# Written-out steps, shorter GpSimd chains, and the high fp16 part of the row projections made by ScalarE

## The chip, the cores and the metric

One core of one Trainium2 chip. The metric is the device time of one execution in microseconds (us), median over the runs. The five engines are TensorE (PE in the profile; PEld is its weight load), VectorE (DVE), ScalarE (ACT), GpSimd (POOL) and SyncE (SP), which here only issues DMAs. Each engine works its own queue in order and waits on semaphores for the others.

## The reference

The input is 64 sequences of 64 rows of 256 features, fp32, and a second input of the same shape. Three post-norm layers follow one another:

- `x = layernorm(x + attention(x))`: 16 heads of 16, two input layernorms (for q and for k, v), a rotary step whose radius is the norm of the row of x, a layernorm of each head of q and k, causal softmax over 64 keys, output projection.
- `x = layernorm(x + xattn(x, ctx))`: each sequence is read the other way, 256 positions of 64 features; 8 heads of 8, a band of 64 on either side, softmax, output projection, relu times the second input, one more projection (bias `b_ct`).
- `x = layernorm(x + ffn(x))`: ternary quantised weights, silu(gate) * up with 1024 hidden features, RMS norm, down projection.

## The kernel before, in words

**Tiles and stages.** 4096 rows are cut into 32 tiles of 128 rows (two sequences). A software pipeline of seven stages A, E, M, P, O, C, D works on seven neighbouring tiles at once: A is the attention's projections and rotary step, E the rest of attention and the first half of the row projections, M the second half, P and O the banded attention, C the feed-forward layer, D the last norm. `steps` (L85) runs 38 steps. Steps 0 to 8 are written out, steps 9 to 29 are a hardware loop of seven turns with three steps each, steps 30 to 37 are written out again. In the loop the semaphore values are computed from the loop's register, and `hold` (L136) adds, behind a wait for such a value, an increment of a semaphore that nobody waits for.

**Order of the work.** Each step has 16 slots, k = 0 to 15. For each engine the order inside a step is written by hand, as a list of `if k == ...` in that engine's block. There is no scheduler: what stands ahead in an engine's list is ahead in its queue. In every slot TensorE makes one pair of score products (`scores`, L362, for the exponentials), one pair for the row maxima (`max_scores`, L375), ScalarE one exponential (`exp`, L682), VectorE one maximum (`unit_max`, L981), and GpSimd in every other slot the band selection (`select`, L787).

**Row projections.** `m_project` (L504) makes, in four parts, q (parts 0, 1) and k (parts 2, 3) of the banded attention: four matmuls into PSUM bank G7 (parts 0, 1, 2) or G5 (part 3). The products that follow take fp16 pairs, a high part and a remainder, so `m_rows` (L1063) of VectorE writes `high = (proj + bias) * low_mask` in fp16 (L1073) and then `rows = (proj + bias) - high` (L1076). Parts 0 and 1 belong to tile E in slots 14 and 15, parts 2 and 3 to tile M in slots 0 and 1 of the next step. `m_project` of part 2 waits for the rows of part 1; part 3 waits until ScalarE has emptied bank G5, which holds the transposed q and k of tile E's attention: in slot 0 ScalarE writes qT (L707) and four copies kT (L710) from there. In slot 1 it writes xnT (L715), the transposed normalised rows of tile A, for which the attention projection `a_project_qk` (L419, matmuls on L423) in slot 2 waits.

**Norms.** A layernorm is `bn_stats` and `bn_aggr` on VectorE (`ln_stats`, L915), then GpSimd's `power` (L802): variance + eps (L805), to the power -0.5 (L807), then the application on VectorE (`ln_apply`, L920). `power_a` (L809) does this for the attention's input and also makes, in five small operations (L814 to L820) and one two-column power (L822), the norm of the row for the rotary step; `rotary_scale` (L846) multiplies with it (L848). `rotary_power` (L838) raises 4 x 8 columns to the power -0.5 in slots 8 to 11; between its parts 2 and 3 stands the inverse root of the RMS norm (L870, slot 10), for which ScalarE's hidden split (L757, slot 11) waits. `xres` (L865) is x1 plus the bias `b_ct`, so that one of the three x1 buffers comes free; VectorE adds it in `c_x2_residual` (L1104).

The transposes of the hidden split are L584, of attention's output L495, of xn L416.

Of the kernel before, what the change touches and what calls it, by code (L numbers as in the profile page):

```python
# [49 lines left out]
FILL = 9  # L50
UNROLL = 3
# [5 lines left out]
class Tile:  # L57


    def __init__(self, base, count=None):  # L60
        self.base, self.count = base, count
        self.buf = base % UNROLL
        self.first = count is None and base == 0

    def number(self):
        return self.base if self.count is None else self.count * UNROLL + self.base

    def at(self, per_tile, k):

        if self.count is None:  # L70
            return self.base * per_tile + k
        return self.count * (UNROLL * per_tile) + (self.base * per_tile + k)

    def dma(self, transfers):

        turn = self.base // UNROLL + 1
        if self.count is None:
            return turn * 16 * transfers
        return self.count * (16 * transfers) + turn * 16 * transfers

    def before(self, tiles=1):
        return Tile(self.base - tiles, self.count)


def steps(eng, step):  # L85


    def stages(base, count=None):
        tiles = []
        for lag in range(DEPTH):  # L90
            live = count is not None or 0 <= base - lag < TILES
            tiles.append(Tile(base - lag, count) if live else None)
        return tiles

    turns = (TILES - FILL - 1) // UNROLL
    for s in range(FILL):
        step(*stages(s))
    with eng.Fori(0, turns) as i:
        for u in range(UNROLL):
            step(*stages(FILL + u, i))  # L100
    for s in range(FILL + turns * UNROLL, TILES + DEPTH - 1):
        step(*stages(s))


def more(tile):

    return tile.count is not None or tile.base + 1 < TILES


def quantises(tile):  # L110

    return tile and tile.count is None and tile.base < WCHUNKS // 2
# [14 lines left out]
def build(nc, t):  # L127
    ctx = ExitStack()
    with ctx:
# [32 lines left out]
        bx_col = sb("bx_col", [128, 8])  # L162
# [6 lines left out]
        x1 = sb("x1", [128, 3, DIM])  # L169
# [497 lines left out]
        def _(act):  # L667
# [19 lines left out]
            def step(A, E, M, P, O, C, D):  # L687
# [10 lines left out]
                for k in range(UNITS):  # L698
# [4 lines left out]
                    if tile:  # L703
                        exp(tile, u)
# [595 lines left out]
```

## Time and profile before

| | us |
|---|---|
| median of 3 runs | 1507.0 |
| lowest and highest run | 1501.06, 1508.32 |
| the profiled execution: its own time | 1502.04 |
| its span from the first to the last instruction | 1500.0 |
| TensorE busy | 1226.9 (82%) |
| VectorE busy | 1048.9 (70%) |
| GpSimd busy | 940.4 (63%) |
| ScalarE busy | 685.8 (46%) |
| granted TensorE clock, mean | 0.843 of 2.4 GHz |

Busy is time in which an engine executes; an engine that waits for a semaphore is idle. The clock is either 1.00 (2.4 GHz) or 0.50 (1.2 GHz) in a short stretch, so a mean between them says how the two share it. In a line of a time line, the second number is the length; consecutive instructions of one form are merged, with their count behind x (the same in the stretches); the brackets give the engine's idle time ahead of it and what ended it.

### The profile page before, as it was taken

How to read it: one execution, taken by the hardware profiler on the slowest of the kernel's cores; microseconds unless marked ns; L12 is line 12 of the kernel's file. 1: busy time of each engine (PE TensorE's matmuls, PEld its weight loads, DVE VectorE, ACT ScalarE, POOL GpSimd, SP SyncE). 2: the span in 40 equal slices, each digit the busy share in tenths (PEclk: the TensorE clock that was granted, in tenths of full speed). 3: DMA queues.
4: the chain of work that ended last, by engine and by line, in shares of the span. 5: the costliest groups of instructions: out<-in, count | busy, mean ns of one | idle time of the engine just before them, and what ended most of it. 6: DMA issues, size and time to landing. Idle time of an engine off the chain costs nothing.

```text
span 1500.0 us, 31034 instructions
## 1 busy us (share of the span) xinstructions
PE 1226.9 (82%) x10456; PEld 709.4 (47%) x10456; DVE 1048.9 (70%) x2215; ACT 685.8 (46%) x1331; POOL 940.4 (63%) x1867
## 2 busy tenths in 40 slices
PE   2266888889988889888998888898897898888765
PEld 1144455555544555544555455555554555554332
DVE  2667667777777777677778777777777777766432
ACT  1222244554554545445545445545544544454442
POOL 2443567767766777677667677767776766754431
PEclk8665688888998899799889889989979988888775
DMA  5000000000000000000000000000000000000000
GB/s 162 15 5 7 12 12 13 16 16 16 17 16 6 18 16 16 14 16 16 16 18 16 9 14 16 16 14 16 16 17 17 16 16 9 9 9 9 11 5 7
DMA packets 26949, 25.65 MB, mean 17 GB/s; under 512 B 6160, under 2 KB 26000, under 8 KB 26768
## 3 DMA queue, kind: packets, MB, share of 16 engines
q1 hardware_dynamic: 26768, 23.37, 5.4%
q8 instruction: 97, 1.59, 0.4%
q14 instruction: 84, 0.69, 0.2%
HBM read 14.18 MB, written 4.19 MB: 12 GB/s over the span
## 4 chain that ended last, share of the span: by engine, by line
PE 45%; DVE 22%; POOL 13%; issue 12%; ACT 5%; SPq 1%; POOLq 0%; DVEq 0%; DMA 0%; ACTq 0%
PE ps L571 8%; PE ps L512 7%; PE ps L400 6%; POOL hsum L842 4%; PE ps L592 3%; DVE rowmax L984 3%; DVE high L1073 3%; ACT hsplit L757 2%; PE ps L423 2%; PE ps L486 2%; POOL prob L794 2%; POOL prob L797 2%; PE ps L455 2%; DVE prob_a L1036 2%; PE ps L436 2%
## 5 line engine op out<-in xcount | busy, mean ns | idle before, releaser
L684 ACT ACTIVATE prob<-ps 128x384 f32<-128x384 f32 x512 | 246.0, 489 | 238.8 <-PE ps L372 236.5
L984 DVE TENSOR_REDUCE rowmax<-ps 128x2 f32<-128x384 f32 x512 | 278.0, 549 | 57.3 <-PE ps L385 47.9
L842 POOL TENSOR_TENSOR hsum<-hsum,minus_half 128x8 f32<-128x8 f32 x128 | 211.4, 1662 | 124.6 <-DVE hsum L1025 124.6
L794 POOL TENSOR_SCALAR_AFFINE_SELECT prob<-prob 128x128 f32<-128x128 f32 (+1 forms) x512 | 186.4, 364 | 68.7 <-ACT prob L684 68.7
L797 POOL TENSOR_SCALAR_AFFINE_SELECT prob<-prob 128x256 f32<-128x256 f32 (+1 forms) x512 | 183.0, 357 | 0.0
L512 PE MATMUL ps<-x,wx_qk 128*128 128x256 f32 x512 | 159.4, 441 | 12.5 <-DVE q_rows L1076 11.7
L805 POOL TENSOR_SCALAR base<-mv 128x1 f32<-128x1 f32 x96 | 32.5, 338 | 217.5 <-DVE mv L918 216.0
L571 PE MATMUL ps<-wgu,xsplitT 128*128 128x512 bf16 x512 | 161.8, 473 | 7.2 <-DVE hid L1125 5.6
L383 PE MATMUL ps<-k_rows,q_rows 24*128 24x192 f16 x512 | 133.2, 265 | 31.2 <-DVE rowmax L984 30.3
L1073 DVE TENSOR_SCALAR high<-ps,bx_col 128x512 f16<-128x512 f32 x128 | 103.3, 807 | 76.2 <-PE ps L512 74.9
L400 PE MATMUL ps<-prob,v_pad 128*32 128x192 f32 x2048 | 138.8, 400 | 0.0
L370 PE MATMUL ps<-q_rows,k_rows 26*128 26x192 f16 x512 | 124.5, 263 | 13.6 <-issue 10.3
L385 PE MATMUL ps<-k_rows,q_rows 24*128 24x192 f16 x512 | 131.0, 261 | 0.0
L512 PEld LDWEIGHTS ps<-x,wx_qk 128*128 128x128 f32 x512 | 106.3, 223 | 37.9 <-DVE q_rows L1076 19.6
L372 PE MATMUL ps<-q_rows,k_rows 26*128 26x192 f16 x512 | 121.5, 256 | 0.0
L370 PEld LDWEIGHTS ps<-q_rows,k_rows 26*128 26x128 f16 x512 | 43.8, 92 | 141.3 <-issue 114.9
L690 ACT ACTIVATE headsT<-ps 128x512 f32<-128x512 f32 x64 | 38.2, 597 | 143.6 <-PE ps L400 143.3
L571 PEld LDWEIGHTS ps<-wgu,xsplitT 128*128 128x128 f16 x512 | 54.0, 115 | 98.4 <-issue 57.4
L584 PE MATMUL ps<-ident,hsplit 128*128 128x128 f16 x512 | 48.2, 250 | 49.6 <-DVE heads L1098 43.6
L400 PEld LDWEIGHTS ps<-prob,v_pad 128*32 128x32 f32 x2048 | 61.2, 125 | 53.7 <-issue 35.5
L1123 DVE SCALAR_TENSOR_TENSOR sg<-th,ps 128x512 f32<-128x512 f32 x64 | 43.7, 683 | 58.6 <-PE ps L571 58.6
L1136 DVE SCALAR_TENSOR_TENSOR hsplit<-hid,hss,hsplit 128x512 f16<-128x512 f32 x64 | 47.5, 743 | 46.7 <-ACT hsplit L757 46.7
(147 smaller groups left out, 2855.7 us busy)
## 6 DMA issues: line engine op xcount, KB each, us to landing
v_swap<-v_own SPq DMA_DIRECT2D x64, 68.0 KB, 2.1
xin<-in_x SPq DMA_DIRECT2D x32, 128.0 KB, 2.2
enc<-in_ctx SPq DMA_DIRECT2D x32, 128.0 KB, 2.2
out<-yout SPq DMA_DIRECT2D x32, 128.0 KB, 1.7
prob<-in_w_gu SPq DMA_DIRECT2D x4, 512.0 KB, 7.7
prob<-in_w_proj SPq DMA_DIRECT2D x2, 512.0 KB, 9.5
q_rows<-negmax SPq DMA_DIRECT2D x64, 8.0 KB
wqkv<-in_Wkv SPq DMA_DIRECT2D x1, 512.0 KB, 4.1
```

The costliest lines, as they stand in the source:

```text
L370: mm(ps[:, b, 0:QW], k_rows[q, tile.buf, ng, 0:128], q_rows[q, tile.buf, ng, 0:QW], start=True, stop=True)
L383: mm(ps[:, b, 0:QW], q_rows[q, tile.buf, ng, 0:128], k_rows[q, tile.buf, ng, 0:QW], start=True, stop=True)
L385: mm(ps[:, b, QW:2 * QW], q_rows[q, tile.buf, ng, 128:256], k_rows[q, tile.buf, ng, 64:256], start=True, stop=True).then_inc(S["mx"], 1)
L400: last = mm(out[:, cols[kb]], v_pad[:, tile.buf, kb, 4 * ng + hq, :], prob[:, 4 * ng + hq, kb, :], start=kb == 0, stop=kb == 1, skip_group ...
L512: last = mm(ps[:, G5 if part == 3 else G7, XT * n:XT * n + XT], wx_qk[:, part, n, :], x1[:, tile.buf, :], start=True, stop=True)
L571: last = mm(ps[:, b, :], xsplitT[:, i, :], wgu[:, i % 2, base + 512 * c:base + 512 * c + 512], start=i == 0, stop=i == 3)
L684: copy(prob[:, u, :, :].rearrange("p a b -> p (a b)"), ps[:, STB + u % 2, 0:2 * QW], ACT.Exp, scale=float(XD) ** -0.5).then_inc(S["exp"], 1)
L794: g.affine_select(out=lead, in_=lead, compare_op=ALU.is_ge, fill=0.0, base=BAND - 64 * kb, pattern=[[0, 2], [1, cut]], channel_multiplier=-1)
L797: last = g.affine_select(out=trail, in_=trail, compare_op=ALU.is_ge, fill=0.0, base=BAND + 64 * kb - cut, pattern=[[0, 2], [-1, QW - cut]] ...
L842: ins = g.tensor_tensor(hsum[:, 1, h], hsum[:, 0, h], minus_half[:, h], ALU.pow)
L984: v.tensor_reduce(rowmax[:, tile.buf, 8 * hq + 2 * ng:8 * hq + 2 * ng + 2], ps[:, MXB + u % 2, 0:2 * QW].rearrange("p (a b) -> p a b", a=2 ...
L1073: v.tensor_scalar(high[:, part % 2, :, :], proj, bias, bx_col[:, 6 + i:7 + i], ALU.add, ALU.mult).then_inc(S["rows_c"], 1)
```

## The change

- The loop is gone: all 38 steps are written out, waits are for constants, and `hold` with its semaphore is gone.
- `high` is made by ScalarE (`project_high`) as an Identity activation with scale and bias columns, four times a tile: parts 2 and 3 of tile M behind the exponentials of slots 0 and 1, parts 0 and 1 of tile E at the end of slots 14 and 15. VectorE's `m_rows` waits for it and makes the remainder alone.
- variance + eps moves from GpSimd to VectorE for all four norms. GpSimd's `power` is one operation.
- For the attention's input, VectorE computes mean squared + variance and its reciprocal behind the statistics, and scales it (`a_eps`) ahead of the normalised rows; the square root of the row's norm and GpSimd's rescaling of the 32 columns are gone, since the norm cancels in the layernorm of the heads but for its eps.
- `xres` is gone: x1 has four buffers, and the sum with the bias is one VectorE instruction.
- In slot 10 the inverse root stands ahead of `rotary_power`'s part instead of behind it.

```diff
-FILL = 9
-UNROLL = 3
+BUFS, X1_BUFS = 3, 4
...
-    turns = (TILES - FILL - 1) // UNROLL
-    for s in range(FILL):
-        step(*stages(s))
-    with eng.Fori(0, turns) as i:
-        for u in range(UNROLL):
-            step(*stages(FILL + u, i))
-    for s in range(FILL + turns * UNROLL, TILES + DEPTH - 1):
-        step(*stages(s))
+def steps(step):
+    for s in range(TILES + DEPTH - 1):
+        step(*(Tile(s - lag) if 0 <= s - lag < TILES else None for lag in range(DEPTH)))
...
-        def hold(eng, semaphore, value):
-            eng.wait_ge(semaphore, value)
-            if not isinstance(value, int):
-                eng.sem_inc(s_passed, 1)
...
 # ScalarE
+                def project_high(tile, part):
+                    i = part // 2
+                    act.wait_ge(S["proj_ps"], tile.at(4, part + 1))
+                    if part >= 2:
+                        act.wait_ge(S["rows"], tile.at(4, part - 1))
+                    elif tile.base:
+                        act.wait_ge(S["rows"], tile.before().at(4, part + 3))
+                    copy(high[:, part % 2, :, :], ps[:, G5 if part == 3 else G7, :].rearrange("p (n t) -> p n t", n=2),
+                         ACT.Identity, bias=bx_col[:, 8 + part:9 + part], scale=bx_col[:, 6 + i:7 + i]).then_inc(S["high"], 1)
+
...
                     if tile:
                         exp(tile, u)
+                    if k < 2 and M:
+                        project_high(M, 2 + k)
                     if k == 0 and E:
                         act.wait_ge(S["qkT_ps"], E.at(1, 1))
...
                         copy(zr[:, :], ps[:, G6, 0:256], ACT.Relu, bias=bx_col[:, 4:5]).then_inc(S["zr"], 1)
+                    if k >= 14 and E:
+                        project_high(E, k - 14)
...
 # GpSimd
-            def power(slot, tile, ready, eps, done):
-                hold(pool, S[ready], tile.at(1, 1))
-                g.tensor_scalar(base[:, slot, 0:1], mv[:, slot, 1:2], EPS, None, ALU.add).then_inc(S[eps], 1)
-                hold(pool, S[eps], tile.at(1, 1))
-                g.tensor_tensor(rstd[:, slot, 0:1], base[:, slot, 0:1], expo[:, 0:1], ALU.pow).then_inc(S[done], 1)
+            def power(slot, tile, ready, done):
+                pool.wait_ge(S[ready], tile.at(1, 1))
+                g.tensor_tensor(rstd[:, slot, :], base[:, slot, :], expo[:, :], ALU.pow).then_inc(S[done], 1)
...
-                    if k == 6 and O:
-                        if C:
-                            hold(pool, S["x2_c"], C.at(2, 1))
-                        g.tensor_scalar(xres[:, :], x1[:, O.buf, :], bx_col[:, 5:6], None, ALU.add).then_inc(S["xres"], 1)
+                    if k == 10 and C:
+                        pool.wait_ge(S["inv_base"], C.at(1, 1))
+                        g.tensor_tensor(hss[:, 3:4], hss[:, 2:3], expo[:, :], ALU.pow).then_inc(S["inv"], 1)
                     if 8 <= k < 12 and A:
                         rotary_power(k - 8)
...
                 def rotary_scale():
-                    hold(pool, S["pool_r"], A.at(2, 1))
-                    g.tensor_scalar(hsum[:, 1, :], hsum[:, 1, :], rstd[:, 0, 1:2], None, ALU.mult).then_inc(S["pool_r"], 1)
-                    hold(pool, S["pool_r"], A.at(2, 2))
+                    pool.wait_ge(S["pool_r"], A.at(1, 1))
...
 # VectorE
-                return v.bn_aggr(mv[:, slot, :], stat[:, slot, 0:6])
+                chain(v.bn_aggr(mv[:, slot, :], stat[:, slot, 0:6]))
+                return v.tensor_scalar(base[:, slot, :], mv[:, slot, 1:2], EPS, None, ALU.add)
...
             def a_stats(tile):
...
-                ln_stats(chain, 0, xin[:, tile.buf, :]).then_inc(S["a_mv"], 1)
+                ln_stats(chain, 0, xin[:, tile.buf, :]).then_inc(S["a_base"], 1)
+                mean, var = mv[:, 0, 0:1], mv[:, 0, 1:2]
+                chain(v.scalar_tensor_tensor(rot[:, 0:1], mean, mean, var, ALU.mult, ALU.add))
+                chain(v.reciprocal(rot[:, 1:2], rot[:, 0:1]))
                 chain.done()
+
+            def a_eps(tile):
+                v.tensor_scalar(rot[:, 2:3], rot[:, 1:2], 4 * EPS / DIM, 1e30, ALU.mult, ALU.min).then_inc(S["rot_eps"], 1)
...
-                    v.tensor_scalar(high[:, part % 2, :, :], proj, bias, bx_col[:, 6 + i:7 + i],
-                                    ALU.add, ALU.mult).then_inc(S["rows_c"], 1)
-                    hold(dve, S["rows_c"], tile.at(4, part + 1))
+                    dve.wait_ge(S["high"], tile.at(4, part + 1))
                     v.scalar_tensor_tensor(rows[:, tile.buf, g:4:2, :], proj, bias,
                                            high[:, part % 2, :, :], ALU.add, ALU.subtract).then_inc(S["rows"], 1)
...
-                    chain(v.tensor_tensor(y2[:, :], ps[:, G6, 0:256], xres[:, :], ALU.add))
+                    chain(v.scalar_tensor_tensor(y2[:, :], ps[:, G6, 0:256], bx_col[:, 5:6], x1[:, C.x1_buf, :], ALU.add, ALU.add))
```

## Rows read from the trace of the kernel before

**Rows 1.** The page: busy time by engine, and the chain that ended last.

```profile
PE 1226.9 (82%) x10456; PEld 709.4 (47%) x10456; DVE 1048.9 (70%) x2215; ACT 685.8 (46%) x1331; POOL 940.4 (63%) x1867
PE 45%; DVE 22%; POOL 13%; issue 12%; ACT 5%; SPq 1%; POOLq 0%; DVEq 0%; DMA 0%; ACTq 0%
```

**Rows 2.** Stretches: length, busy PE, PEld, DVE, ACT, POOL, then clock, DMA, GB/s.

```profile
392.30:1258.30 866.00, 757.52 (x6826) 442.47 (x6825) 652.21 (x1408) 437.16 (x861) 608.83 (x1219) 0.90 0.05 15
556.90:596.40 39.50, 35.57 (x327) 20.84 (x326) 31.00 (x69) 20.72 (x41) 29.05 (x59) 0.91 0.05 15
723.10:765.90 42.80, 37.85 (x326) 22.21 (x325) 31.04 (x69) 20.89 (x41) 29.06 (x59) 0.84 0.06 16
1258.30:1299.70 41.40, 36.62 (x327) 21.46 (x326) 31.32 (x68) 20.71 (x41) 29.23 (x58) 0.88 0.04 11
```

**Rows 3.** Time line of TensorE, 1289 to 1300: start, length, line, tiles, count.

```profile
1291.27 1.03 PE L512 MATMUL ps<-x,wx_qk 128*128 128x256 f32 x4
1293.99 1.13 PE L512 MATMUL ps<-x,wx_qk 128*128 128x256 f32 x4 [0.40 <-DVE q_rows L1076]
1295.64 1.13 PE L512 MATMUL ps<-x,wx_qk 128*128 128x256 f32 x4
1296.97 1.98 PE L423 MATMUL ps<-wqkv,xnT 128*128 128x512 f32 x4
```

**Rows 4.** Time line of ScalarE over the same border of two steps.

```profile
1293.20 0.56 ACT L707 ACTIVATE qT<-ps,lncol 128x256 f32<-128x256 f32 x1
1293.66 1.92 ACT L710 ACTIVATE kT<-ps,kgain 128x256 f32<-128x256 f32 x4
1295.83 0.41 ACT L715 ACTIVATE xnT<-ps 128x256 f32<-128x256 f32 x1
```

**Rows 5.** Groups by line (busy, mean ns | idle before); one VectorE start.

```profile
L690 ACT ACTIVATE headsT<-ps 128x512 f32<-128x512 f32 x64 | 38.2, 597 | 143.6 <-PE ps L400 143.3
L707 ACT ACTIVATE qT<-ps,lncol 128x256 f32<-128x256 f32 x32 | 18.1, 564 | 44.1 <-PE ps L443 42.1
L715 ACT ACTIVATE xnT<-ps 128x256 f32<-128x256 f32 x32 | 12.4, 386 | 3.8 <-PE ps L416 3.3
L1044 DVE RECIPROCAL arec<-ps 128x16 f32<-128x16 f32 x32 | 7.8, 244 | 12.4 <-PE ps L486 12.4
L1130 DVE TENSOR_SCALAR hss<-hss 128x1 f32<-128x1 f32 x32 | 4.6, 145 | 3.9 <-ACT sq_junk L749 3.9
L1073 DVE TENSOR_SCALAR high<-ps,bx_col 128x512 f16<-128x512 f32 x128 | 103.3, 807 | 76.2 <-PE ps L512 74.9 <-DVE y L1107 1.2
...
1299.70 0.68 DVE L1001 TENSOR_TENSOR qk<-ps,qkv_bias 128x512 f32<-128x512 f32 x1
```

**Rows 6.** Time line of TensorE, step 1258 to 1300: its largest gap.

```profile
1282.64 0.61 PE L584 MATMUL ps<-ident,hsplit 128*128 128x128 f16 x8 [2.23 <-DVE heads L1098]
```

**Rows 7.** Group of the rotary powers; then the time line ahead of that gap.

```profile
L842 POOL TENSOR_TENSOR hsum<-hsum,minus_half 128x8 f32<-128x8 f32 x128 | 211.4, 1662 | 124.6 <-DVE hsum L1025 124.6
...
1276.37 0.26 DVE L1044 RECIPROCAL arec<-ps 128x16 f32<-128x16 f32 x1
...
1278.93 0.49 ACT L684 ACTIVATE prob<-ps 128x384 f32<-128x384 f32 x1
1279.42 0.55 POOL L870 TENSOR_TENSOR hss<-hss,expo 128x1 f32<-128x1 f32 x1
1280.01 1.15 ACT L757 ACTIVATE hsplit<-hid,hss 128x1024 f16<-128x1024 f32 x1 [0.59 <-POOL hss L870]
```

**Rows 8.** Waits of TensorE; part 2 behind a jump back; two short stretches.

```profile
PE ps L370 <- issue: 10.3, 6, 2.1
...
758.94 1.69 PE L512 MATMUL ps<-x,wx_qk 128*128 128x256 f32 x4
...
759.30:762.50 3.20, 3.20 (x13) 1.97 (x12) 2.21 (x4) 2.67 (x6) 0.88 (x3) 0.50 0.02 5
1284.90:1288.10 3.20, 3.20 (x16) 2.62 (x14) 1.34 (x3) 2.53 (x4) 3.11 (x8) 0.50 0.00 0
```

More of the change, by code:

```diff
@@ L57, with __init__ @@
 class Tile:
[L60 to L66, printed above, removed]
+    def __init__(self, base):
+        self.base = base
+        self.buf = base % BUFS
+        self.x1_buf = base % X1_BUFS
+        self.first = base == 0
     def at(self, per_tile, k):
-        if self.count is None:
-            return self.base * per_tile + k
-        return self.count * (UNROLL * per_tile) + (self.base * per_tile + k)
+        return self.base * per_tile + k
     def dma(self, transfers):
[L76 to L79, printed above, removed]
+        return (self.base // BUFS + 1) * 16 * transfers
     def before(self, tiles=1):
[L82 to L93, printed above, removed]
-    turns = (TILES - FILL - 1) // UNROLL
-    for s in range(FILL):
-        step(*stages(s))
-    with eng.Fori(0, turns) as i:
-        for u in range(UNROLL):
-            step(*stages(FILL + u, i))
-    for s in range(FILL + turns * UNROLL, TILES + DEPTH - 1):
-        step(*stages(s))
+        return Tile(self.base - tiles)
+def steps(step):
+    for s in range(TILES + DEPTH - 1):
+        step(*(Tile(s - lag) if 0 <= s - lag < TILES else None for lag in range(DEPTH)))
 def more(tile):
-    return tile.count is not None or tile.base + 1 < TILES
+    return tile.base + 1 < TILES
 def quantises(tile):
-    return tile and tile.count is None and tile.base < WCHUNKS // 2
+    return tile and tile.base < WCHUNKS // 2
 def unit_of(slot, lag, this, last):
@@ L271, in _ @@
         def _(sp):
[L272 removed]
+            rows = lambda dram, tile: dram[tile.base * ROWS:(tile.base + 1) * ROWS, :]
             def load_x(tile):
@@ L326, in step @@
                 if D:
-                    hold(sp, S["yout"], D.at(1, 1))
+                    sp.wait_ge(S["yout"], D.at(1, 1))
                     sp.dma_start(rows(t["out"], D), yout[:, D.buf, :]).then_inc(s_out[D.buf], 16)
-            steps(sp, step)
+            steps(step)
             for b in range(3):
@@ L661, in step @@
                         e_transpose_probs(0)
-            steps(pe, step)
+            steps(step)
         @block.scalar
@@ L770, in _ @@
             rstd_h = hss[:, 3:4]
-            steps(act, step)
+            steps(step)
         @block.gpsimd
@@ L787, in select @@
             def select(tile, chunk):
-                hold(pool, S["exp"], tile.at(UNITS, 2 * chunk + 2))
+                pool.wait_ge(S["exp"], tile.at(UNITS, 2 * chunk + 2))
                 u = slice(2 * chunk, 2 * chunk + 2)
@@ L1223, in _ @@
             a_norm(Tile(0))
-            steps(dve, step)
+            steps(step)
 def layout(x, ctx_2048, w):
```

124 lines of the change are left out of this document (55 added, 69 removed).

## The prediction

> **What bounds it now.** I read the page's busy shares and its chain first [rows 1]. TensorE is busy for 82% of the span and holds 45% of the chain; VectorE has 22%, GpSimd 13%, ScalarE 5%. No engine is full, so the program is a ring of hand-offs, and the question is which waits of TensorE's queue the change makes longer or shorter. Everything below is counted in steps. A full step (all seven tiles alive) takes 41.4 us in the written-out code behind the loop; the 21 looped steps take 866.0 us, so 41.24 each; a loop step without the jump back takes 39.5 and one that holds the jump back takes 42.8 [rows 2]. 26 steps (6 to 31) are full.
>
> Then the step's own clockwork, by time lines of the written-out step 1258 to 1300 and its border to the next. TensorE has one large gap, 2.23 us ahead of the first hidden transpose [rows 6]. Its border runs nearly gapless: q/k projection part 1 at 1291.27, part 2 at 1293.99, part 3 at 1295.64, the attention projection L423 at 1296.97 [rows 3]. ScalarE uses the time of part 2 for the attention's qT and four kT copies: the first starts at 1293.20, the last ends at 1293.66 + 1.92 = 1295.58, and part 3, whose bank they empty, starts 0.06 us later [rows 3, 4]. There is no slack between those copies and part 3: this is the row on which the forecast rests.
>
> **The change, part by part.**
>
> *ScalarE makes the high part.* The new activation for part 2 stands in ScalarE's queue ahead of the qT/kT copies, that for part 3 ahead of the xnT copy; those for parts 0 and 1 stand last in slots 14 and 15. An engine works its queue in order, so at the border ScalarE now waits for part 2 before it begins qT. The price of the new operation (128x512 from PSUM, a scale and a bias column) isn't in the trace. A plain copy of 512 columns takes 597 ns; a scaled and biased one of 256 takes 564 and a plain one of 256 386, so 178 for the two columns: 0.78 us [rows 5]. The bounds are 0.60 and 0.78; I take 0.78, since it has the same operands as the 564 row.
> The Trainium skill's page "ScalarE: Activation LUTs", section "What ACT_TABLE_LOAD costs", gives a formula for an activation (a fixed part, one per column, one per column operand) that comes to an estimated 0.80 us here; by it the sum would be 26 x 0.04 = 1 us more.
> Working from the rows:
> - part 2 ends at 1293.99 + 1.13 = 1295.12. High: 1295.16 to 1295.94. qT and kT take 2.38 (1293.20 to 1295.58) and begin 0.1 before the high ends, as neighbours on this queue do (qT would have ended at 1293.76, kT began at 1293.66): done at 1298.22 [rows 3, 4].
> - part 3 starts at about 1298.27 in place of 1295.64: +2.6 us, TensorE idle but for two score pairs and the xn transposes.
> - part 3 ends 1.13 later; the second high takes 0.78 and the xnT copy behind it 0.41, less the overlap of 0.1, and L423 needs xnT. From the end of part 3 to L423 that is 0.04 + 0.78 - 0.10 + 0.41 + 0.05 = 1.18, where 0.20 stood (1296.77 to 1296.97): +1.0 [rows 3, 4].
> So +3.6 a step; with 0.60 for the high it is 2 x 0.18 less, and part 2 starts 0.2 earlier because 0.60 + 0.75 undercuts VectorE's 0.81 + 0.75: +3.0. Nothing later takes it up. The next TensorE waits (for the softmax of E, then for the hidden split) all hang on work that TensorE itself starts behind L423. VectorE sheds 4 x 0.81 = 3.2 us a step [rows 5], but at the border it then waits for ScalarE, and its 31.3 busy us of 41.4 [rows 2] say it was not full. I cost the relief at nothing.
>
> *GpSimd's chains.* It sheds the four variance additions, four rotary helpers, the rescaling and xres. TensorE's large gap is its only place on the path: two powers of 1.66 each, then the inverse root at 1279.42, then ScalarE's hidden split at 1280.01 after 0.59 us of idleness [rows 6, 7]. The inverse root now goes ahead of the second of those powers, but the split could gain only the 0.59, as the exp in front of it ends at 1279.42. VectorE takes over three small chained operations behind the mean and variance of the next tile, just ahead of the reciprocal at 1276.37 [rows 7]: at 145 to 244 ns each [rows 5] and 0.03 between them, about 0.65 us. That delays attention's transposes, the values behind them, ScalarE's copy of these and so the exp by 0.65: the split starts at 1280.07, +0.06. The eps addition for x1 puts 0.2 more ahead of VectorE's second low part and the row maximum that TensorE waits for. Together +0.3; bounds 0 (the additions hide) and 0.6. The fourth x1 buffer and the fused x2 sum cost nothing: the two-operand sum becomes one instruction of the same shape, read from the same bank.
>
> *Written-out steps.* Gone are the pauses at the jump back (six of 10.3 us in all [rows 8]) and the register waits. But the written-out steps of the trace take 41.4 against the loop's mean of 41.24 [rows 2]: 21 x 0.1 = +2 at most, and I take +1. That loop step's 39.5 is the other bound (a gain of 1.8 a step).
>
> *TensorE's clock.* After the large gap the trace shows 1284.9 to 1288.1 at 0.50, that is 1.2 GHz, TensorE busy all through, and 0.50 again behind the pause at a jump back, at this very border, where part 2 then takes 1.69 instead of 1.13 [rows 8]. Such a 3.2 us stretch holds 1.6 us of work at full clock, so it costs 1.6. The new 2.6 us hole may add one a step, or only shift those that there are; I take half, +0.8 (bounds -1.0, from the step at 0.91, and +1.6).
>
> Sum: 26 x (3.6 + 0.3 + 0.8) = 122; some 10 for the five partly filled steps with both projections and attention (2 to 5 and 32; the first are held by weight work); +1. The profiled execution took 1502.04 us, 0.3% under the median of 1507.0; against it 1502 + 133 = **1635 us**.
>
> **Rivals.**
> 1. *The delay is partly absorbed.* If the large gap doesn't follow the border, its 2.23 us shrink by that much: 26 x (3.9 - 2.2) + 10 = 54, so 1556. For: it is the one gap wide enough. Against: its chain begins at TensorE's own transposes of the probabilities. 0.09.
> 2. *Faster: VectorE's relief counts and ScalarE's queue doesn't hold part 3.* The place is the same border: it decides whether the qT/kT copies are through when part 3's turn comes, and for that part 2 would have to end 2.6 us earlier. Then the terms are 0.59 a step at the hidden split, 0.8 at L1001 (VectorE starts it at 1299.70, 0.8 after L423's end near 1298.9 [rows 3, 5]) and the six pauses: 26 x 1.4 + 10 = 46, so 1456. For: VectorE waits for the projections as the border stands. Against: the order of the queue as written. 0.05.
> The Trainium skill's page "Perfetto Trace Analysis", section "Optimizing Scalar/DVE Operations", says that moving work to ScalarE may pay if VectorE is saturated. Would it hold, a bound VectorE would give 26 x 3.2 = 83 us back, 1419; the trace speaks against it, as the busy share above shows.
> 3. *A wash.* The order costs about 3, and two 0.50 stretches a step vanish with the new rhythm: 1500 to 1510. 0.05.
> 4. *The clock falls further.* Two more stretches a step: 26 x (3.9 + 3.2) + 11 = 196, so 1698. 0.09.
>
> **How the numbers follow.** The forecast's case has 0.72 and spans 26 x 2.8 = 73, so 1575 (3.0 for the order, the small operations hidden, the clock slightly kinder), to 26 x 6.2 + 18, so 1680. Rivals 1 and 4 and the fast ones lie outside: a chance of 0.28 less what case 1's upper and case 4's lower edge lend, near 2 in 10. A measurement of this kernel tells some 0.5% from no change. Faster by more than that 0.05, within it 0.05, slower 0.90.
>
> **What the changed profile would show.** Right: ScalarE's idle time moves to the new activation, waiting for the projection; part 3 starts right behind the last kT copy, some 3 us after part 2's end; L423 waits for the xnT copy; a step takes 44 to 47 us; the activation takes 0.6 to 0.8 us; VectorE's busy time falls by near 90 us. Wrong: part 3 within 1 us of part 2's end, or full steps at 42 us or less with that hole present, which would mean that a later gap took it up.

## The result, and the profile after

The changed kernel takes 1666.2 us (median of 4 runs, 1664.8 to 1674.2) where the kernel before took 1506.9 beside it: a ratio of 1.1076, with a 95% interval of 1.103 to 1.1122. The profiled execution took 1664.8 us, its span is 1662.9, the mean granted clock 0.802. Here and below a median is over all runs of a kernel, and a ratio over those within 1.5% of its fastest.

The page's busy shares and chain, as [rows 1]: VectorE has shed 31 us, ScalarE has gained 86, GpSimd has shed 96, and TensorE is busy 64 us longer with almost the same instructions. TensorE and ScalarE have gained in the chain (45% and 5% before), and GpSimd is nearly out of it (1%, 13% before).

```profile
PE 1291.1 (78%) x10392; PEld 737.3 (44%) x10456; DVE 1018.2 (61%) x2311; ACT 771.6 (46%) x1459; POOL 844.1 (51%) x1546
PE 54%; DVE 26%; ACT 14%; issue 5%; SPq 1%; POOL 1%; DMA 0%; DVEq 0%; POOLq 0%; ACTq 0%
```

Steps 9 to 31 of the changed kernel as one stretch, with the columns of [rows 2]. From here on a stretch is counted from VectorE's first reading of the attention's q/k projection (`qk`, L1001 before, L969 here) in step 9 to that in step 31, 22 full steps.

```profile
436.34:1463.67 1027.33, 848.40 (x7108) 486.05 (x7152) 665.82 (x1541) 516.26 (x990) 575.50 (x1056) 0.84 0.05 13
```

The same stretch before:

```profile
392.30:1299.70 907.40, 794.14 (x7151) 463.93 (x7150) 683.53 (x1475) 457.88 (x902) 638.06 (x1277) 0.90 0.05 15
```

A step has grown from 907.40 / 22 = 41.25 us to 46.70. TensorE's busy time per step grew from 36.10 to 38.56, its idle time from 5.15 to 8.13. The stretch begins 44 us later, which is more than the full steps ahead of it explain, and ends as far from the end as before.

TensorE at the border of two steps, as [rows 3]. Part 2 starts at 1406.73, part 3 at 1411.01, the attention projection (now L392) at 1414.22.

```profile
1406.73 1.13 PE L481 MATMUL ps<-x,wx_qk 128*128 128x256 f32 x4 [0.43 <-DVE q_rows L1042]
...
1408.06 0.44 PE L385 MATMUL ps<-ident,xn 128*128 128x128 f32 x2
1411.01 2.08 PE L481 MATMUL ps<-x,wx_qk 128*128 128x256 f32 x4 [2.50 <-ACT kT L691]
...
1414.22 3.41 PE L392 MATMUL ps<-wqkv,xnT 128*128 128x512 f32 x4 [0.71 <-ACT xnT L696]
```

ScalarE over the same border, as [rows 4]: it stands idle ahead of each `high`, and qT, the kT copies and xnT stand behind it.

```profile
1407.90 0.78 ACT L674 ACTIVATE high<-ps,bx_col 128x512 f16<-128x512 f32 x1 [1.70 <-PE ps L481]
1408.57 0.56 ACT L688 ACTIVATE qT<-ps,lncol 128x256 f32<-128x256 f32 x1
1409.03 1.93 ACT L691 ACTIVATE kT<-ps,kgain 128x256 f32<-128x256 f32 x4
1410.82 0.51 ACT L653 ACTIVATE prob<-ps 128x384 f32<-128x384 f32 x1
1413.12 0.78 ACT L674 ACTIVATE high<-ps,bx_col 128x512 f16<-128x512 f32 x1 [1.78 <-PE ps L481]
1413.80 0.37 ACT L696 ACTIVATE xnT<-ps 128x256 f32<-128x256 f32 x1
```

From the start of part 2 to that of part 3 it is 4.28 us where 1.65 stood; from the end of part 3 (1413.09) to L392 1.13 where 0.20 stood. This is no picked border: in all 22 of the stretch (below: at all borders) the two are 4.28 and 1.14. (Before, with the loop, they are 1.85 and 0.29 in the mean; in v_high and b_written below, written out, 1.65 and 0.21 every time.) And both products behind the gaps take longer than before, 2.08 for 1.13 and 3.41 for 1.98. Two stretches of the changed kernel over them, with the clock as the third number from the end:

```profile
1411.20:1413.00 1.80, 1.80 (x4) 0.98 (x4) 0.00 (x0) 0.14 (x1) 0.00 (x0) 0.50 0.00 0
1413.20:1417.60 4.40, 3.69 (x10) 1.58 (x7) 1.89 (x5) 1.35 (x3) 1.77 (x5) 0.55 0.00 0
```

So the gap of 2.50 us is followed by 1.2 GHz for part 3 and for most of L392. L392 is slow at every border: 3.39 to 3.78 us, and 1071 ns in the mean of its instructions for 663 of L423 before. Part 3 takes 1.99 to 2.08 in ten of the 22 steps and 1.21 to 1.38 in the other twelve, so the border shown has the longer form of it.

```profile
L674 ACT ACTIVATE high<-ps,bx_col 128x512 f16<-128x512 f32 x128 | 99.5, 778 | 217.8 <-PE ps L481 217.2
L481 PE MATMUL ps<-x,wx_qk 128*128 128x256 f32 x512 | 178.4, 482 | 97.7 <-ACT kT L691 77.9 <-DVE q_rows L1042 18.6 <-DVE x L881 1.2
L392 PE MATMUL ps<-wqkv,xnT 128*128 128x512 f32 x128 | 117.4, 1071 | 27.3 <-ACT xnT L696 27.3
```

The new operation takes 778 ns, the 0.78 of the forecast. (The Trainium skill's formula in "ScalarE: Activation LUTs", section "What ACT_TABLE_LOAD costs", gave an estimated 0.80; the trace agrees.)

### The profile page after: what moved, and what is told of

It is laid out like the page before. It is cut to its first block, busy times and chain, and to the rows that moved or that the text cites. A ratio compares the mean times of both kernels' runs of the same rounds, so it can differ in the third digit from the quotient of the medians.

```text
span 1662.9 us, 27693 instructions
## 1 busy us (share of the span) xinstructions
PE 1291.1 (78%) x10392; PEld 737.3 (44%) x10456; DVE 1018.2 (61%) x2311; ACT 771.6 (46%) x1459; POOL 844.1 (51%) x1546
## 3 DMA queue, kind: packets, MB, share of 16 engines
q8 instruction: 84, 1.38, 0.3%
## 4 chain that ended last, share of the span: by engine, by line
PE 54%; DVE 26%; ACT 14%; issue 5%; SPq 1%; POOL 1%; DMA 0%; DVEq 0%; POOLq 0%; ACTq 0%
PE ps L481 10%; PE ps L369 8%; PE ps L392 7%; PE ps L540 6%; ACT high L674 4%; PE ps L561 4%; ACT kT L691 4%; DVE rowmax L944 3%; PE ps L455 3%; DVE amax L1001 2%; DVE hsplit L1102 2%; DVE prob_a L1004 2%; PE ps L405 2%; DVE sg L1089 2%; DVE hid L1091 2%
## 5 line engine op out<-in xcount | busy, mean ns | idle before, releaser
L787 POOL TENSOR_TENSOR rstd<-base,expo 128x1 f32<-128x1 f32 x128 | 85.1, 665 | 356.9 <-DVE base L878 356.8
L481 PE MATMUL ps<-x,wx_qk 128*128 128x256 f32 x512 | 178.4, 482 | 97.7 <-ACT kT L691 77.9
L674 ACT ACTIVATE high<-ps,bx_col 128x512 f16<-128x512 f32 x128 | 99.5, 778 | 217.8 <-PE ps L481 217.2
L779 POOL TENSOR_SCALAR_AFFINE_SELECT prob<-prob 128x256 f32<-128x256 f32 (+1 forms) x512 | 192.8, 377 | 0.0
L481 PEld LDWEIGHTS ps<-x,wx_qk 128*128 128x128 f32 x512 | 110.7, 234 | 136.6 <-ACT kT L691 85.6
L540 PE MATMUL ps<-wgu,xsplitT 128*128 128x512 bf16 x480 | 140.1, 443 | 17.3 <-issue 7.7
L369 PE MATMUL ps<-prob,v_pad 128*32 128x192 f32 x2048 | 146.6, 418 | 0.0
L1042 DVE SCALAR_TENSOR_TENSOR k_rows<-ps,bx_col,high 128x512 f16<-128x512 f32 x64 | 48.0, 751 | 157.4 <-ACT high L674 157.3
L392 PE MATMUL ps<-wqkv,xnT 128*128 128x512 f32 x128 | 117.4, 1071 | 27.3 <-ACT xnT L696 27.3
L1042 DVE SCALAR_TENSOR_TENSOR q_rows<-ps,bx_col,high 128x512 f16<-128x512 f32 x64 | 48.0, 751 | 113.4 <-ACT high L674 113.4
L798 POOL TENSOR_TENSOR rot<-qk,sinT 128x256 f32<-128x256 f32 x64 | 46.8, 753 | 101.9 <-DVE qk L969 101.9
```

What stands on the lines that cost most here:

```text
L369: last = mm(out[:, cols[kb]], v_pad[:, tile.buf, kb, 4 * ng + hq, :], prob[:, 4 * ng + hq, kb, :], start=kb == 0, stop=kb == 1, skip_group ...
L392: last = mm(ps[:, G7, :], xnT[:, i, :], wqkv[:, i, 0:512], start=i == 0, stop=i == 1)
L481: last = mm(ps[:, G5 if part == 3 else G7, XT * n:XT * n + XT], wx_qk[:, part, n, :], x1[:, tile.x1_buf, :], start=True, stop=True)
L540: last = mm(ps[:, b, :], xsplitT[:, i, :], wgu[:, i % 2, base + 512 * c:base + 512 * c + 512], start=i == 0, stop=i == 3)
L674: copy(high[:, part % 2, :, :], ps[:, G5 if part == 3 else G7, :].rearrange("p (n t) -> p n t", n=2), ACT.Identity, bias=bx_col[:, 8 + par ...
L779: last = g.affine_select(out=trail, in_=trail, compare_op=ALU.is_ge, fill=0.0, base=BAND + 64 * kb - cut, pattern=[[0, 2], [-1, QW - cut]] ...
```

## The experiments

Two questions. Is it the two places in ScalarE's queue that cost, and how much of it is idle time, how much clock? And is the rest of the change the wash I took it for? Theory: the order. Rivals: the extra work of ScalarE or the relief of VectorE matters wherever it stands, or the rest of the change does.

The per-step numbers of all runs stand in one table. Each row is worked out from one stretch of 22 steps (9 to 31) like the two above: length / 22, TensorE's busy time / 22, the difference of both as idle time, and the time at 1.2 GHz as 2 x (1 - granted clock) x length / 22, the clock taken finer than the rows print it. The time is the median of that kernel's runs; the ratio is to the kernel before on the same chip. m_both, m_part2, m_part3 and v_high ran on one chip, the kernels below v_high in the table on another; where two kernels of different chips lie close, the ratios decide.

| kernel | time | ratio, 95% interval | step | TensorE busy | idle | at 1.2 GHz |
|---|---|---|---|---|---|---|
| before | 1507 | | 41.2 | 36.1 | 5.1 | 8.5 |
| after | 1666 | 1.108 [1.103, 1.112] | 46.7 | 38.6 | 8.1 | 15.2 |
| m_both | 1503 | 0.996 [0.992, 1.000] | 41.1 | 36.0 | 5.1 | 9.2 |
| m_part2 | 1496 | 0.992 [0.988, 0.996] | 41.0 | 35.1 | 5.9 | 6.7 |
| m_part3 | 1604 | 1.064 [1.059, 1.068] | 44.7 | 36.8 | 7.9 | 11.3 |
| v_high | 1458 | 0.964 [0.958, 0.969] | 39.7 | 34.3 | 5.4 | 5.0 |
| fill | 1566 | 1.045 [1.040, 1.050] | 43.2 | 36.8 | 6.4 | 5.4 |
| b_act | 1696 | 1.131 [1.126, 1.135] | 48.2 | 39.4 | 8.8 | 17.8 |
| b_written | 1489 | (see there) | 40.9 | 36.1 | 4.8 | 10.1 |
| m_both_late | 1490 | 0.992 [0.989, 0.994] | 41.0 | 36.1 | 4.8 | 10.2 |
| v_late | 1485 | 0.990 [0.986, 0.994] | 40.7 | 35.9 | 4.8 | 9.2 |
| v_fill | 1437 | 0.958 [0.952, 0.964] | 39.7 | 36.5 | 3.2 | 4.2 |
| bw_fill | 1419 | 0.945 [0.940, 0.951] | 38.7 | 35.8 | 2.8 | 2.2 |
| vl_fill | 1414 | 0.942 [0.936, 0.947] | 38.5 | 35.8 | 2.7 | 2.0 |

**Moving the new operation behind what it held up.** Three kernels, the changed one with one or both of the `high` operations moved within the same slot. m_both has both edits, m_part2 the first, m_part3 the second.

```diff
                     if tile:
                         exp(tile, u)
-                    if k < 2 and M:
-                        project_high(M, 2 + k)
...
                         last.then_inc(S["qkT"], 1)
+                    if k == 0 and M:
+                        project_high(M, 2)
...
                         copy(xnT[:, :, :].rearrange("p a b -> p (a b)"), ps[:, G6, 0:256], ACT.Copy).then_inc(S["xnT"], 1)
+                    if k == 1 and M:
+                        project_high(M, 3)
```

> The changed kernel, with ScalarE's high of part 2 moved behind the four kT copies and that of part 3 behind the xnT copy. Theory Q (the queue order at the border costs the time): part 3 starts within 0.1 us of the last kT copy as before, full steps fall from 46.7 to some 41, the time to 1500 (1485 to 1520). Rival H (the detour over ScalarE costs wherever it stands): above 1600. Rival S (VectorE's new small operations or the written-out code cost the time): above 1600 too, with the border repaired.

> Only the high of part 2 moved behind the kT copies; that of part 3 still stands ahead of xnT. Theory Q: the xnT share alone is left, 26 x 1.0 us plus some lost clock, 1545 (1525 to 1575). Rivals H and S: above 1620.

> Only the high of part 3 moved behind xnT; that of part 2 still stands ahead of qT and kT. Theory Q: the kT share is left, 26 x 2.6 us plus lost clock, 1610 (1585 to 1635). Rivals H and S: within 10 us of the changed kernel's 1666.

m_both took 1503 us: the whole loss is gone by moving two operations past five and one others, with ScalarE's work the same (its stretch has 511.8 busy us against 516.3). In it part 3 starts 1.81 us behind part 2 at all borders. m_part3, which leaves the one ahead of the kT copies, took 1604, near the 1610 expected. m_part2 leaves the one ahead of xnT and took 1496 where 1545 was expected: a miss. Two groups show why. L392 in m_part2:

```profile
L392 PE MATMUL ps<-wqkv,xnT 128*128 128x512 f32 x128 | 69.2, 667 | 32.6 <-ACT xnT L698 32.6
```

The same in m_part3:

```profile
L392 PE MATMUL ps<-wqkv,xnT 128*128 128x512 f32 x128 | 116.1, 1061 | 6.1 <-ACT xnT L696 6.1
```

In m_part2 the wait for xnT is all there, 32.6 us in the execution (1.14 from part 3's end to L392 at all borders), but L392 runs at full clock, 667 ns. In m_part3 that wait is gone and L392 still takes 1061 ns: its slow clock comes with the hole ahead of part 3. Alone, the wait of some 1 us costs the products behind it no clock, and m_part2 is no slower than m_both; what the border lost in clock hung on the hole of 2.5 us.

**The high part back on VectorE, the rest of the change kept.**

```diff
-                    if k < 2 and M:
-                        project_high(M, 2 + k)
...
-                    if k >= 14 and E:
-                        project_high(E, k - 14)
...
+                    v.tensor_scalar(high[:, part % 2, :, :], proj, bias, bx_col[:, 6 + i:7 + i],
+                                    ALU.add, ALU.mult).then_inc(S["high"], 1)
                     dve.wait_ge(S["high"], tile.at(4, part + 1))
```

> The changed kernel with the high part back on VectorE; written-out steps, GpSimd's shorter chains and VectorE's small operations stay. Theory Q: the rest of the change is a wash, 1500 (1485 to 1520), full steps 41 to 41.7. Rival S: above 1600. If the relief of VectorE is worth something, the kernel with both highs moved is faster than this one by up to 26 x 0.8 = 20 us.

v_high took 1458 us, 42 less than expected and 50 less than before. So ScalarE's `high` costs 1666 - 1458 = 208 us as placed (217 by the two ratios), more than the whole loss, and the rest of the change is no wash in this company: written-out steps and chains together gain 50 us here. The stretch of v_high, to be read against the two of the first section:

```profile
384.39:1256.66 872.27, 753.65 (x7108) 443.60 (x7151) 723.05 (x1630) 454.19 (x902) 582.45 (x1057) 0.94 0.05 15
```

Its TensorE idles no less than before (5.4 us a step against 5.1), though VectorE is fuller by 39.5 us. The gain is in the clock: 0.94 for 0.90, busy time 34.3 for 36.1. Both m_both and v_high are free of the border's long waits, and VectorE has 57 us less to do in m_both's stretch (665.6 for 723.1). That bought 0.3 us of idle time a step, and m_both is 45 us slower all the same. But the relief's worth is not isolated by this pair: m_both's borders (1.81 and 0.51) are still 0.46 us longer than v_high's (1.65 and 0.21), which may hide as much, the two run at unlike clocks (9.2 and 5.0 us a step at 1.2 GHz), and m_both was not run with the filling products used below.

**The other way round: before, with ScalarE making the high part at the same places** (loop and GpSimd's chains as they were; the operation is that of the change's diff).

```diff
+                    if k < 2 and M:
+                        project_high(M, 2 + k)
...
+                    if k >= 14 and E:
+                        project_high(E, k - 14)
...
-                    v.tensor_scalar(high[:, part % 2, :, :], proj, bias, bx_col[:, 6 + i:7 + i],
-                                    ALU.add, ALU.mult).then_inc(S["rows_c"], 1)
-                    hold(dve, S["rows_c"], tile.at(4, part + 1))
+                    hold(dve, S["high"], tile.at(4, part + 1))
```

> The kernel before, its loop and GpSimd chains kept, with ScalarE making the high part in the same places of its queue as in the changed kernel. Theory Q: this alone makes nearly all of the loss, 1645 (1630 to 1670). Rival S (the rest of the change has a share): below 1620.

It took 1696 us, 194 more than before (1502 beside it) and 51 more than expected: a miss in size. Its two groups show the same pair of waits with the same sizes as in the changed kernel (74.7 and 29.1 against 77.9 and 27.3), and the same slow L423:

```profile
L512 PE MATMUL ps<-x,wx_qk 128*128 128x256 f32 x512 | 182.3, 491 | 89.1 <-ACT kT L722 74.7 <-DVE q_rows L1088 13.8 <-DVE x L935 0.5
L423 PE MATMUL ps<-wqkv,xnT 128*128 128x512 f32 x128 | 118.5, 1081 | 29.1 <-ACT xnT L727 29.1
```

The edit alone therefore brings the loss (here with pairs of 4.41 and 1.23 in the mean at the borders), from either side: 194 added to before, 208 taken from after. The idle time it brings is 3.6 us a step here; the rest is clock, 17.8 us a step at 1.2 GHz against 8.5.

**All steps written out, nothing else** (the loop of `steps` replaced by one plain loop over all 38).

> The kernel before with all 38 steps written out and nothing else changed. If written-out code is a wash: 1505 (1498 to 1515), steps of 41.3. If the jump-back pauses were worth their 10.3 us and the middle steps' 39.5 us became the rule: 1460 to 1490. If code loading costs: above 1530.

Three of its four runs took 1489 to 1491 us, one 1447.7; with so split a set no ratio is given. The wash (1498 or more) did not come; 1489 lies at the upper end of the second case, whose steps of 39.5 us did not come either (40.9). The profiled one is of the three: TensorE's idle time falls by 0.4 us a step, as the six pauses of [rows 8] would give (10.3 / 22 = 0.47), and the time at 1.2 GHz rises from 8.5 to 10.1. The single run had a mean granted clock of 0.872 against their 0.834 to 0.836. The same program has two rhythms of the clock (which parts of a step run at 1.2 GHz) 42 us apart. Its fastest run is below v_high's median of 1458 and level with v_high's fastest, 1446.4, so v_high gains on the written-out kernel only against its other three runs.

**The clock's share: filling the two holes.** In the changed kernel TensorE gets four products more ahead of part 3 and one ahead of the attention projection, identity times a part of `wqkv` into a part of a bank that nobody reads. It has then as much to wait for, but does not stand still.

```diff
+                def fill(count):
+                    if O:
+                        for _ in range(count):
+                            mm(ps[:, OTB, 256:512], ident[:, :], wqkv[:, 0, 0:256], start=True, stop=True)
...
                     if k == 1 and M:
+                        fill(4)
                         m_project(M, 3)
                     if k == 2 and A:
+                        fill(1)
                         a_project_qk()
```

> The changed kernel, with five extra fp32 products of 256 columns (some 0.5 us each at full clock) into a part of a PSUM bank that nobody reads then: four ahead of part 3, one ahead of the attention projection, so that TensorE works through both holes. They add work and take no wait away. Theory C (the holes cost twice: their own length, and the fall of the clock in part 3 and the attention projection behind them): part 3 back to 1.13 us from 2.08 and the attention projection to 1.98 from 3.41, 26 x 2.4 = 62 us less, 1604 (1590 to 1630). Rival (the clock falls for other reasons, or the fall costs nothing): 1666 or more.

1566 us: 101 less than the changed kernel (94 by the two ratios), where 62 were expected, by adding work. TensorE's time line at the border (L481 are parts 2 and 3, L568 the products added, two instructions each):

```profile
1271.68 1.13 PE L481 MATMUL ps<-x,wx_qk 128*128 128x256 f32 x4 [0.43 <-DVE q_rows L1049]
...
1273.29 1.89 PE L568 MATMUL ps<-wqkv,ident 128*128 128x256 f32 x8
1275.96 1.13 PE L481 MATMUL ps<-x,wx_qk 128*128 128x256 f32 x4 [0.78 <-ACT kT L698]
...
1278.23 1.98 PE L392 MATMUL ps<-wqkv,xnT 128*128 128x512 f32 x4 [0.24 <-ACT xnT L703]
```

At all borders part 3 still starts 4.28 us behind part 2, and L392 1.14 behind part 3's end, as in the changed kernel: the order's delay is untouched. But part 3 takes 1.13 (mean 1.64 unfilled) and L392 1.98 (mean 3.66), so the slow clock of both came of TensorE standing still and not of their late start. The 101 us are more than the clock's share of the change: TensorE's busy time had risen by 2.46 us a step, 64 us in 26 steps, and filled the kernel has less time at 1.2 GHz (5.4 us a step) than the one before (8.5).

**The small operations ahead of the attention's quotient.** `a_stats`, with its three new small operations, moved behind `e_attn` in slot 9, first in m_both (m_both_late), then in v_high (v_late).

```diff
-                    if k == 9 and A and more(A):
-                        a_stats(A.before(-1))
                     if k == 9 and E:
                         e_attn()
+                    if k == 9 and A and more(A):
+                        a_stats(A.before(-1))
```

> As the kernel with both highs moved, and VectorE makes the next tile's statistics with their three small operations behind the attention's quotient instead of ahead of it. If those operations ate the 0.59 us that the earlier inverse root offered: 0.6 us a step, up to 15 us below the kernel with both moved. If not: the same within 5 us.

> The changed kernel with the high on VectorE, and the next tile's statistics with their small operations behind the attention's quotient. They open a gap of 0.51 us a step ahead of the attention's transposes. If TensorE gets that time back: 26 x 0.5 = 13 us less, 1445 (1435 to 1455). If the large gap ahead of the hidden transposes takes it up, or the clock's rhythm takes it back: 1457 or more.

m_both_late took 1490 us, 13 less than m_both, but on another chip; the ratios, 0.992 and 0.996, have overlapping intervals, so no gain is shown. Its idle time is 0.3 us a step less, its time at 1.2 GHz 1.1 more. v_late took 1485 where v_high had 1458: slower, where 1445 was expected, and here the ratios, 0.990 and 0.964, are apart. The wait it was to remove stands here in v_high, first in VectorE's time line:

```profile
1233.22 0.42 DVE L872 BATCH_NORM_STATS2 stat<-xin 128x6 f32<-128x256 f32 x1
1233.67 0.18 DVE L873 BATCH_NORM_AGGREGATE mv<-stat 128x2 f32<-128x6 f32 x1
1233.89 0.15 DVE L874 TENSOR_SCALAR base<-mv 128x1 f32<-128x1 f32 x1
1233.96 0.21 DVE L949 SCALAR_TENSOR_TENSOR rot<-mv 128x1 f32<-128x1 f32 x1
1234.20 0.16 DVE L950 RECIPROCAL rot<-rot 128x1 f32<-128x1 f32 x1
1234.40 0.26 DVE L1008 RECIPROCAL arec<-ps 128x16 f32<-128x16 f32 x1
1234.69 0.42 DVE L1010 TENSOR_TENSOR attn<-ps,arec 128x256 f32<-128x256 f32 x1
```

And TensorE behind it:

```profile
1235.17 0.44 PE L464 MATMUL ps<-ident,attn 128*128 128x128 f32 x2 [0.51 <-DVE attn L1010]
```

In v_late this wait is gone, and TensorE idles 0.6 us a step less; the stretch's clock is what turned it:

```profile
388.88:1283.19 894.31, 788.95 (x7108) 460.09 (x7151) 722.76 (x1629) 454.90 (x902) 572.94 (x1057) 0.89 0.05 15
```

0.89 against 0.94. The busy time rose by 1.6 us a step, which with the 0.6 of idle time makes the step 1.0 longer. Why this arrangement has the slower rhythm I could not read from the trace.

**The same comparison at a like clock.** To take the clock out, the filling products went ahead of the large gaps that all versions have: two ahead of the transposes of x2 (slot 5), three ahead of those of the hidden split (slot 12). v_fill is v_high with them, vl_fill is v_late with them, bw_fill is b_written with them.

```diff
+                def fill(count):
+                    if O:
+                        pe.wait_ge(S["ot"], O.at(2, 1))
+                        for _ in range(count):
+                            mm(ps[:, OTB, 0:256], ident[:, :], wqkv[:, 0, 0:256], start=True, stop=True)
...
                     if k == 5 and C:
+                        fill(2)
                         c_transpose()
...
                     if k == 12 and C:
+                        fill(3)
                         c_transpose_hidden(0)
```

> The changed kernel with the high on VectorE, and with extra fp32 products into a free PSUM bank in TensorE's two largest gaps (two ahead of the x2 transposes, three ahead of the hidden transposes); no wait is taken away and work is added. Theory C (the clock's falls behind those gaps cost half their length): 4.96 us a step at half clock become 2 or less, 26 x 1.5 = 39 us less, 1420 (1405 to 1440). Rival (the falls cost little, as TensorE would wait anyhow): 1457 or more.

> The kernel before, written out, with the same extra products in the same gaps. It compares the kernels at a like clock. If the gain of GpSimd's shorter chains over the written-out kernel (1489 to 1458) was the clock's rhythm alone: within 6 us of the filled kernel with GpSimd's changes. If the chains themselves are worth it: 15 to 30 us above that one.

> High on VectorE, late statistics, and the extra products in both gaps. If the two gains add: 5 to 13 us below the filled kernel without late statistics, 1410. If the large gap takes up the later place of the statistics: the same within 4 us.

b_written went from 1489 to 1419 and v_late from 1485 to 1414, both with near 2 us a step at 1.2 GHz where 10.1 and 9.2 stood. v_high went from 1458 to 1437, inside the range expected but not by the mechanism expected: its time at 1.2 GHz fell by 0.8 us a step only, the two ratios overlap, and its 22 steps are as long as before (872.5 and 872.3 us); what the profiled execution gained lies ahead of them and behind. The stretch of v_fill, columns as in the first section:

```profile
378.20:1250.67 872.47, 802.76 (x7328) 480.97 (x7371) 720.44 (x1629) 454.82 (x902) 577.58 (x1057) 0.95 0.05 15
```

That of bw_fill:

```profile
379.82:1230.18 850.36, 787.76 (x7328) 472.12 (x7371) 686.14 (x1476) 455.04 (x902) 641.83 (x1276) 0.97 0.06 16
```

That of vl_fill:

```profile
379.59:1227.60 848.01, 787.85 (x7328) 469.95 (x7371) 720.30 (x1629) 454.78 (x902) 571.32 (x1057) 0.97 0.06 16
```

v_fill and vl_fill differ by the place of the statistics alone, and now the later place gives back 23 us (5 to 13, or nothing, were expected), where unfilled it had cost 27 (39 by the ratios). Of the 1.1 us a step between them 0.4 is idle time, the rest clock. bw_fill and vl_fill have the same clock of 0.97, and there the two forms of GpSimd's and VectorE's chains take the same time: 1419 and 1414, ratios with overlapping intervals, 2.8 and 2.7 us of idle time a step. v_fill, which has the chains as the change has them, is 18 us slower than bw_fill: 0.3 us a step (8 us in 26 steps) of idle time, the rest again a clock of 0.95. Neither case of bw_fill's expectation came: it was to be level with v_fill or above it, and is below. So the changes to the chains, which unfilled had seemed to gain some 30 us (1489 to 1458), gain nothing in the filled kernels, and cost a little where the statistics stand ahead of the quotient. vl_fill, at 1414 us, is the fastest kernel of the study and beats both before and after.

## Why the prediction was right

The forecast was 1635 in a range of 1575 to 1680, slower with 0.90; it is 1666, so the direction and the range held. By its steps:

- **The order of ScalarE's queue** was the cause, and right nearly to the nanosecond, at all 22 borders. Part 3 was to start 4.28 us behind part 2's start (1293.99 to 1298.27): 4.28. L392 was to start 1.18 behind part 3's end: 1.13. The activation was to take 0.78: 778 ns. That is 2.63 + 0.93 = 3.56 a step against 3.6; TensorE's idle time rose by 2.98, since the pauses at the jump back, 0.47 a step, went away at the same time. (Against the mean border of the loop, 1.85 and 0.29, the order costs 3.28; the written-out border that the prediction read is the one that v_high and b_written have throughout.) Nothing later took it up, so rival 1 (1556) falls: TensorE's waits ahead of the hidden transposes (in total, times, longest) were

```profile
PE ps L584 <- DVE heads L1098: 43.6, 31, 2.3
```

before and are

```profile
PE ps L553 <- DVE heads L1064: 42.5, 31, 1.9
```

after. m_both, m_part3, b_act and v_high show the cause from four sides. The two parts don't add up, though: the one ahead of L423, the 1.0, is worth nothing alone (m_part2) and 62 us, 2.4 a step, on top of the other (m_part3 1604, after 1666). In the stretch that is 2.0 us a step, 1.8 of it busy time, though L392 is as slow in m_part3 (3.70 in the mean); which products it falls on I did not trace.
- **The clock** was mis-sized: +0.8 a step, "I take half", bounds -1.0 to +1.6. TensorE's busy time per step rose by 2.5 against before, above the upper bound: in the mean of the 22 steps part 3 went from 1.16 to 1.64 and L392 from 1.98 to 3.66, together 2.2, as both ran wholly or in part at 1.2 GHz behind the new hole. The row that should have said so is the one I used for the price, [rows 8]: behind a pause of some 2 us, part 2 took 1.69. The new hole is as long and comes every step. The range held because its upper edge, 6.2 a step, reached above its own bounds (3.6 + 0.6 + 1.6 = 5.8) towards rival 4; that much of it was luck.
- **The sum and the partly filled steps.** The stretch of 22 steps grew by 120 us (5.45 a step), what is ahead of it by 44, what is behind it by -1: together 163, the difference of the spans (1662.9 - 1500.0). 26 full steps at 5.45 are 142, which leaves 21 for the partly filled ones and the written-out code, where I had 10 and 1. The forecast's 133 lacks 20 in the full steps (5.45 for 4.7) and 10 at the edge.
- **GpSimd's chains and the small operations**, +0.3 a step with bounds 0 and 0.6: v_high shows the statistics delaying the transposes of the attention's output by 0.51 us where I had 0.65 (a gap that isn't there in most steps of the changed kernel itself), and at filled holes idle time differs by 0.3 a step. The term's size was within its bounds; that it would move the clock as well I had not costed.
- **VectorE's relief**, costed at nothing: m_both (1503) is not faster than v_high (1458), with 57 us less work for VectorE in the stretch and 0.3 us a step less of idle time on TensorE; with the 0.46 by which its borders are longer it would be some 0.7. So a worth of up to 20 us (an estimate, 26 x 0.7) is not ruled out; it is small beside the loss either way. Rival 2 (1456) falls, as ScalarE's queue did hold part 3, and with it the 1419 for a bound VectorE. Its busy time was to fall by near 90 us and fell by 31, a miss: 103 went with L1073 [rows 5], 33 came back in the slower application of the norms (last section), and 36 in the small operations, the three and the eps additions as the changed kernel's groups have them (16.6 + 19.6). The additions' row:

```profile
L878 DVE TENSOR_SCALAR base<-mv 128x1 f32<-128x1 f32 x128 | 19.6, 153 | 4.4
```

- **Written-out steps**, +1: b_written is 13 us under the 1502 beside it in three runs of four and 54 in the fourth. The pauses give 0.4 a step, some 10 us; the rest is the clock's. The bound there was added up wrong: 21 x 0.16 is +3, not +2.
- **Rivals 3 and 4.** No net time at 1.2 GHz vanished (15.2 us a step for 8.5), so the wash falls. Rival 4 had two more stretches of 3.2, 6.4 us a step; it was one new one of 6.8 (1410.3 to 1417.1, inside the last row below), while of the two before, 6.7 us and the 3.2 of [rows 8], the longer became 3.4. The longer stretch of one step before:

```profile
1264.30:1271.00 6.70, 6.38 (x34) 2.71 (x36) 4.62 (x11) 2.36 (x4) 4.51 (x11) 0.50 0.01 2
```

The three of one step after:

```profile
1379.40:1382.80 3.40, 3.07 (x21) 1.21 (x15) 3.26 (x8) 1.43 (x3) 2.58 (x5) 0.53 0.02 5
1389.60:1393.00 3.40, 3.29 (x28) 1.61 (x26) 2.17 (x10) 0.99 (x4) 3.03 (x3) 0.53 0.00 0
1409.70:1416.80 7.10, 5.09 (x11) 2.48 (x12) 2.21 (x6) 3.07 (x7) 1.23 (x4) 0.54 0.00 0
```

Its mechanism held, then, with 6.7 us at 1.2 GHz for the 6.4 priced; but only part of that time is work, so it cost 2.5 us of busy time a step and not 3.2. Over the 22 steps the stretches at 1.2 GHz went from 44 to 72.

Left open is what settles a rhythm of the clock. The ten versions without filling have 30.5 to 31.8 us of busy time a step once half of the time at 1.2 GHz is taken off, so step lengths follow from idle time and clock; but which of several arrangements with 5 us of idle time gets 5 us at 1.2 GHz and which 10, no run here tells, and b_written shows both in one program.

## What to carry to other kernels

Cost a moved operation by what stands behind it in the new engine's queue and by what it waits for, not by its duration: 0.78 us of ScalarE work cost 5 to 7 us a step because five copies and a bank's release stood behind it. The hole of 2.5 us in TensorE was paid twice, once as idle time and once in the clock of the products behind it; the one of 1 us by itself was not. Products whose result nobody reads, put ahead of the wait, bought the second part back and more (101 us here). Before a small edit is judged by a few per cent, compare it at a like granted clock: here one edit changed sign and another's gain vanished, and one program ran 42 us apart in two runs.

## What the runs showed of the hardware that I had not expected

- **Two rhythms of one program.** b_written ran three times in 1489 to 1491 us and once in 1447.7, with mean granted clocks of 0.834 to 0.836 and of 0.872.
- **A slow stretch outlasts the hole.** The clock falls at 1410.3, 0.7 us before the hole of 2.50 us ends. TensorE then works for 2.5 us, idles for 0.71, works on, and is at 1.2 GHz until 1417.1, 6.1 us behind the end of the hole. In m_part2, with the second gap alone, L392 took 667 ns.
- **VectorE beside GpSimd.** The shorter chain lets the application of x1's or x2's norm start at the same time as GpSimd's 128x512 product. In the changed kernel's time line VectorE has 1.14 us for it:

```profile
1443.44 1.14 DVE L881 TENSOR_SCALAR x<-y,mv,rstd 128x256 f32<-128x256 f32 x1
```

and GpSimd's has the product right beside it:

```profile
1443.38 1.05 POOL L814 TENSOR_TENSOR qkn<-rot,hsum 128x512 f32<-128x512 f32 x1
```

It is so in most steps: of the 64 applications 46 take over 0.9 us, and each of the 46 overlaps a GpSimd product of 128x512 by more than 0.5 us (30 the one above, 16 the rotary step's on L800); in the kernel before none takes over 0.65. In the groups the kernel before has

```profile
L921 DVE TENSOR_SCALAR x<-y,mv,rstd 128x256 f32<-128x256 f32 x64 | 30.5, 477 | 16.8 <-POOL rstd L807 16.8
```

and the changed one

```profile
L881 DVE TENSOR_SCALAR x<-y,mv,rstd 128x256 f32<-128x256 f32 x64 | 63.7, 995 | 2.4 <-POOL rstd L787 2.4
```

477 ns became 995, so against 14.4 us less waiting for GpSimd stand 33.2 us of slower work. The Trainium skill's page "SBUF — State Buffer", section "Who interferes with whom", says that VectorE shares one pair of its ports with GpSimd and that this pair is an exclusive lock; the trace agrees in direction, with v_high at 768 ns and b_written at 506 between the two. No run here isolates the port, and the profile's times of GpSimd are rough.
